# Separate PSUM banks for VectorE's and ScalarE's tiles in the attention loop of a three-block kernel

## The edit

Before, each new tile, of whichever reader, took the pair of banks whose last fill lay longest ago (least recently used), out of all three pairs; a tile of 512 columns or fewer took the single bank unless one of the last three fills had been there. After, while the loop runs, the ring that VectorE reads (`first` is true) has the first two pairs, for its narrow tiles too, and the ring that ScalarE reads has the third pair, and for its narrow tiles the single bank or a half of the third pair. The `hold` of the `up` tiles, which made their pair count as filled one fill later, is gone. `shared` is never set in the kernel. Outside the loop wide tiles go by the same rule as before, without that `hold`, and narrow ones as before. The order in which TensorE issues is unchanged.

```diff
-    def place(self, pe, ring, n, wide, hold):
+    def place(self, pe, ring, n, wide):
         pairs = [(2 * k, 2 * k + 1) for k in range(len(self.wide))]
-        alone = 2 * len(self.wide)
+        alone = (2 * len(self.wide),)
+        if self.looping and not self.shared:
+            pairs = pairs[:2] if ring.first else pairs[2:]
+        halves = [(u,) for p in pairs for u in p]
         if wide:
             units = min(pairs, key=self.last)
-            bank = self.wide[units[0] // 2][:, :]
+        elif not self.looping:
+            units = min(halves + [alone], key=self.last)
+        elif ring.first and not self.shared:
+            units = min(pairs, key=self.last)[:1]
         else:
-            units = (alone,)
-            if self.looping and self.last(units) > self.now - 3:
-                units = min(pairs, key=self.last)[:1]
-            elif not self.looping:
-                units = min([(u,) for p in pairs for u in p] + [(alone,)], key=self.last)
-            u = units[0]
-            bank = self.single[:, :] if u == alone else self.wide[u // 2][:, u % 2 * 512:(u % 2 + 1) * 512]
+            units = alone if self.last(alone) < self.now - 2 else min(halves, key=self.last)
...
-            self.stamp[u] = self.now + hold
+            self.stamp[u] = self.now
...
-        D_RING = Ring(BANKS, sem("max_bank_full"), sem("max_bank_empty"))
-        A_RING = Ring(BANKS, sem("score_bank_full"), sem("score_bank_empty"))
+        D_RING = Ring(BANKS, sem("max_bank_full"), sem("max_bank_empty"), True)
+        A_RING = Ring(BANKS, sem("score_bank_full"), sem("score_bank_empty"), False)
...
-                bank = D_RING.fill(pe, f"{tag} up", wide=True, hold=1)
+                bank = D_RING.fill(pe, f"{tag} up", wide=True)
```

More of the change, by code:

```diff
@@ L138, in __init__ @@
         self.now = 0
-        self.looping = False
+        self.looping = self.shared = False
     def last(self, units):
         return max(self.stamp.get(u, -9) for u in units)
-    def place(self, pe, ring, n, wide, hold):
+    def place(self, pe, ring, n, wide):
         pairs = [(2 * k, 2 * k + 1) for k in range(len(self.wide))]
-        alone = 2 * len(self.wide)
+        alone = (2 * len(self.wide),)
+        if self.looping and not self.shared:
+            pairs = pairs[:2] if ring.first else pairs[2:]
+        halves = [(u,) for p in pairs for u in p]
         if wide:
             units = min(pairs, key=self.last)
-            bank = self.wide[units[0] // 2][:, :]
-        else:
-            units = (alone,)
-            if self.looping and self.last(units) > self.now - 3:
-                units = min(pairs, key=self.last)[:1]
-            elif not self.looping:
-                units = min([(u,) for p in pairs for u in p] + [(alone,)], key=self.last)
-            u = units[0]
-            bank = self.single[:, :] if u == alone else self.wide[u // 2][:, u % 2 * 512:(u % 2 + 1) * 512]
+        elif not self.looping:
+            units = min(halves + [alone], key=self.last)
+        elif ring.first and not self.shared:
+            units = min(pairs, key=self.last)[:1]
+        else:
+            units = alone if self.last(alone) < self.now - 2 else min(halves, key=self.last)
+        u = units[0]
+        if wide:
+            bank = self.wide[u // 2][:, :]
+        else:
+            bank = self.single[:, :] if units == alone else self.wide[u // 2][:, u % 2 * 512:(u % 2 + 1) * 512]
         need = {}
@@ L171, with __init__ @@
 class Ring(Turns):
-    def __init__(self, banks, full, empty):
+    def __init__(self, banks, full, empty, first):
         super().__init__()
-        self.banks, self.full, self.empty = banks, full, empty
+        self.banks, self.full, self.empty, self.first = banks, full, empty, first
         self.taken = 0
@@ L180, in __init__, with fill @@
         self.where = []
-    def fill(self, pe, name, turn="side", wide=False, hold=0):
+    def fill(self, pe, name, turn="side", wide=False):
         self.filled += 1
@@ L186, in fill @@
         self.turns.append(turn)
-        self.where.append(self.banks.place(pe, self, self.filled, wide, hold))
+        self.where.append(self.banks.place(pe, self, self.filled, wide))
         return self.where[-1]
```

## What the kernel has to compute

```python
def reference(x, ...):
    x = x + attn_a(_layernorm(x), ...)     # keys within 128 positions
    x = x + ffn(_layernorm(x), ...)        # causal attention, then up/silu/down with a gate
    x = x + attn_b(_layernorm(x), ...)     # attention over channels
    x = x + ffn(_layernorm(x), ...)        # the same F again
    return x
# attention of F, for b = 2, s = 1024, H = 16, hd = 8
a = jnp.einsum('bhqd,bhkd->bhqk', q, k) * hd ** (-0.5)
a = jax.nn.softmax(jnp.where(mask, -1000000000.0, a), axis=-1)
out = jnp.einsum('bhqk,bhkd->bhqd', a, v)
```

## The kernel as it stood

| | value |
|---|---|
| time, median of 3 runs | 1014.91 us (1006.94 to 1017.47) |
| the profiled execution's own time | 1021.61 us |
| its span | 1019.9 us |
| TensorE busy | 787.0 us (77%) |
| VectorE busy | 675.2 us (66%) |
| ScalarE busy | 470.4 us (46%) |
| GpSimd busy | 196.2 us (19%) |
| chain that ended last, by engine | PE 53%; DVE 29%; ACT 7%; issue 4%; SPq 4% |

### One profiled run, no edit

One profiled execution on the slowest core, in us unless ns is written; L12 is line 12 of the kernel. 1 busy time (PEld: TensorE's weight loads), 2 busy tenths in 40 slices (PEclk: granted clock), 3 DMA queues, 4 the chain that ended last, 5 costly groups with the idle time before them and its releaser, 6 DMA issues.

```text
span 1019.9 us, 17571 instructions
## 1 busy us (share of the span) xinstructions
PE 787.0 (77%) x7033; PEld 350.7 (34%) x7033; DVE 675.2 (66%) x1185; ACT 470.4 (46%) x600; POOL 196.2 (19%) x257
## 2 busy tenths in 40 slices
PE   3578898879577677778878877787887678877767
PEld 2144454433222222233433322434442223342235
DVE  7485464765678777777566776775578587667433
ACT  2324343335234466655344565443456554446731
POOL 7310600003000412111012151121111511201120
PEclk9787878989987999999998789998999898999987
DMA  2422410110310020110000012100100311010000
GB/s 63 109 62 76 134 29 21 33 33 1 94 48 25 22 75 24 32 32 17 1 17 1 3 62 64 30 3 3 31 2 1 92 34 32 1 33 3 22 1 21
DMA packets 45568, 35.39 MB, mean 35 GB/s; under 512 B 10760, under 2 KB 45232, under 8 KB 45360
## 3 DMA queue, kind: packets, MB, share of 16 engines
q1 hardware_dynamic: 43104, 33.34, 11.6%
q10 hardware_dynamic: 2384, 0.94, 0.5%
HBM read 23.37 MB, written 10.49 MB: 33 GB/s over the span
## 4 chain that ended last, share of the span: by engine, by line
PE 53%; DVE 29%; ACT 7%; issue 4%; SPq 4%; DMA 2%; ACTq 1%; POOL 0%; DVEq 0%
PE pv_bank L609 14%; DVE neg_max L1259 10%; DVE neg_max_low_keys L1259 7%; PE wide_bank L551 6%; PE wide_bank L579 6%; PE wide_bank L827 3%; ACT probs L1039 3%; PE wide_bank L559 3%; PE wide_bank L843 3%; SPq L1002 3%; PE wide_bank L586 2%; PE wide_bank L642 2%; PE wide_bank L782 2%; DVE stats L1277 1%; PE single_bank L650 1%
## 5 line engine op out<-in xcount | busy, mean ns | idle before, releaser
L1039 ACT ACTIVATE probs<-wide_bank 128x1024 f32<-128x1024 f32 (+2 forms) x392 | 360.6, 931 | 361.1 <-PE wide_bank L579 239.3
L1259 DVE TENSOR_REDUCE neg_max<-wide_bank 128x4 f32<-128x1024 f32 (+3 forms) x256 | 269.5, 1070 | 158.0 <-PE wide_bank L559 157.0
L609 PE MATMUL pv_bank<-probs,v_all 128*9 128x512 f32 (+3 forms) x2112 | 221.2, 494 | 37.0 <-ACT pv_t L1019 34.8
L579 PE MATMUL wide_bank<-q_rows,k_rows 64*128 64x512 bf16 (+3 forms) x1056 | 147.9, 327 | 76.6 <-DVE neg_max L1259 35.9
L551 PE MATMUL wide_bank<-k_rows,q_rows 62*128 62x256 bf16 (+3 forms) x1024 | 149.3, 334 | 51.8 <-DVE neg_max L1259 17.3
L1259 DVE TENSOR_REDUCE neg_max_low_keys<-wide_bank 128x2 f32<-128x1024 f32 x128 | 154.2, 1220 | 49.2 <-PE wide_bank L551 48.4
L1682 POOL TENSOR_SCALAR_AFFINE_SELECT probs<-probs 128x512 f32<-128x512 f32 x128 | 82.5, 647 | 513.7 <-ACT probs L1039 513.5
L551 PEld LDWEIGHTS wide_bank<-k_rows,q_rows 62*128 62x128 bf16 x1024 | 40.8, 96 | 218.4 <-issue 78.0
L579 PEld LDWEIGHTS wide_bank<-q_rows,k_rows 64*128 64x128 bf16 x1056 | 44.9, 97 | 160.9 <-issue 47.4
L609 PEld LDWEIGHTS pv_bank<-probs,v_all 128*9 128x9 f32 x2112 | 31.7, 89 | 117.3 <-issue 56.9
L559 PE MATMUL wide_bank<-causal_n,ident_by_half 64*128 64x128 bf16 (+2 forms) x768 | 56.4, 227 | 0.0
(11 more groups left out here) (252 smaller groups left out, 795.6 us busy)
## 6 DMA issues: line engine op xcount, KB each, us to landing
qk_parts<-qk_split SPq DMA_DIRECT2D x12, 768.0 KB, 3.9
q_rows<-qk_parts SPq DMA_DIRECT2D x96, 48.0 KB
k_rows<-qk_parts SPq DMA_DIRECT2D x92, 48.0 KB
q_rows<-qk_parts SPq DMA_DIRECT2D x96, 32.0 KB
k_rows<-qk_parts SPq DMA_DIRECT2D x92, 32.0 KB
q_rows<-qk_parts SPq DMA_DIRECT2D x96, 16.0 KB
q_rows<-neg_max_rows SPq DMA_DIRECT2D x96, 4.0 KB
b_qkv_w<-L_attn_b_w_qkv SPq DMA_DIRECT2D x1, 1536.0 KB, 6.3
```

The costliest lines, as they stand in the source:

```text
L579: mm = nc.tensor.matmul(bank[:, e, u * nq:(u + 1) * nq], KA[g.par][rows, i, kb * P:(kb + 1) * P], QA[g.par][rows, c, i, q0 - c * CH:q0 - c ...
L609: mm = nc.tensor.matmul(pv[j * VW:j * VW + HD + 1, at:at + nq], VALL[:, g.heads.start + j, kb, :], PR[:, j, own:own + nq], start=new, stop ...
L1039: nc.scalar.activation(dst, src, ACT.Exp, scale=HSCALE).then_inc(A_RING.empty, 1)
L1259: v.tensor_reduce(dst[:, :, pairs[0]:pairs[0] + ni, qb], src[:, :, :, 0:nk], AX.X, ALU.max, negate=True).then_inc(D_RING.empty, 1)
```

## Expected

It took TensorE's fixed issue order, stalling on two readers of its banks, now VectorE, as the bound. Terms of -20, +13 and +20 us summed to about +13 us: 1028 us, range 993 to 1065 us.

## Measured

New time over old: 1.056, so slower.

The kernel became slower: 1071.54 us (median of 4 runs, 1070.68 to 1073.22) against 1016.19 us for the kernel before (4 runs). The ratio is 1.056, 95% interval 1.048 to 1.064. The profiled execution had a span of 1071.5 us, before 1019.9 us. A few executions, of the kernel before too, ran in a slower state and are left out of every ratio; among them is the profiled one of the kernel with all narrow tiles put back (1292.94 us at a granted clock of 0.55), so its trace is not read.

The account below looks back on a forecast made before the run.

Parts of the forecast that it names:

- It gives VectorE no more depth: In the loop: two max tiles could be outstanding before too, so most of the 65 us wait reappears elsewhere.
- A gain of 20 us from score fills no longer waiting for VectorE: In the loop: of the 65 us score fills wait for VectorE, about 20 us gained where side work makes VectorE late.
- 13 us for the serial pair in dense stretches: Dense causal stretches: one pair for all score tiles costs 0.08 us a tile; about half of 320 tiles, 13 us.
- The pace before, taken as 1.45 us a tile: Dense causal stretches before the change: fourteen score tiles took 20.34 us, 1.45 us each, against about 1.53 after.
- Nothing in the windowed groups: Windowed stage: value products lie between all score tiles, so no cost was counted for the serial pair.
- 20 us for ScalarE's narrow tiles in the pair: Over the loop: ScalarE's narrow side tiles put a fill and a copy into the score tiles' chain, estimated 20 us.

## Looking back

### Why the prediction was wrong

It forecast slower, 1028 us with a range up to 1065; measured were 1071.54 us, a loss of 55 us where 13 were forecast. The direction held, the size did not, and the main term was missing.

The main cause is where the narrow tiles (512 columns or fewer) go, not the parting of the wide ones. Counted over the program's fills, VectorE reads 56 narrow tiles in the loop, 47 of them the row tiles that carry the maxima; before, 50 of the 56 had the single bank, and with the change all of them lie in its two pairs, among the max tiles. ScalarE's narrow tiles kept the single bank for 59 of 84, but the other 25 now all fall into the one pair of the score tiles, where before 26 were spread over three pairs. With the narrow tiles of both put back and the wide tiles still parted, the ratio to the kernel before fell from 1.056 to 1.015, some 42 us; with VectorE's alone put back to 1.035, with ScalarE's alone to 1.045. With both put back and the last of the 24 groups sharing all pairs, it was 1.006, no more than with all banks shared throughout (1.006). Which reader's narrow tiles weigh more is not settled: TensorE's idle time in the loop, 221.8 us after the change, was 210.9 us with VectorE's put back and 206.4 us with ScalarE's, and the first kernel was the faster one at a higher granted clock.

Step by step:

- *"It gives VectorE no more depth"*, that is, VectorE keeps two tiles outstanding as before and loses nothing: this is the step that failed. The change takes depth away. A wide tile needs both banks of a pair, so while a narrow tile holds one of VectorE's two pairs, one pair is left for max tiles, and the narrow tile itself waits until a max tile has been read. TensorE issues in a fixed order, so all behind it waits too. Max fills waited 45.2 us for maxima where they had waited 29.0, and row tiles 12.2 us where they had not waited for them at all. The prediction did not follow VectorE's narrow tiles through the new rule and counted no cost for them; with them alone put back, 2.1 points came back (about 21 us), max fills waited 34.5 us, and row tiles no longer waited for max tiles.
- *A gain of 20 us from score fills no longer waiting for VectorE*: the waits did vanish, 65 us of them, but in their place stood 66.2 us for Exps, 20.6 us for copies and the longer waits above. TensorE's idle time in the loop grew by 31.8 us. There was no gain in sum.
- *13 us for the serial pair in dense stretches*: the pace was forecast well, the number of tiles was not. In the dense causal groups without side work a group took 30.26 us after and 29.05 before, 0.06 us a tile where 0.08 was forecast. But only three of the sixteen causal groups besides the last are so dense, not half of them: that is under 4 us, an estimate from three times 1.21 us. It stayed with the narrow tiles put back and the last group shared (30.17 us in such a group at a full clock), and was no part of the loss in sum: in that kernel score fills waited 68.7 us for Exps, and groups 8 to 22 took 656.3 us against 654.8 before. The right direction of the forecast owes little to this term.
- *The pace before, taken as 1.45 us a tile*: this does not hold in the last group, which has no max tiles of a next group to make. Before, its 20 score tiles took 20.31 us, about 1.0 us each. After, they took 33.41 us. These 13.1 us were not in the sum; a fallen clock has a part in them. Sharing the banks in this group alone brought 11.7 us of them back in the trace, and 6.1 us in the median time of the kernel.
- *Nothing in the windowed groups*: they took 6.4 us more. TensorE's idle time there grew by 11.6 us, from 45.1 to 56.7, while its matmuls ran 5.2 us shorter at a granted clock of 0.90 in place of 0.86. Score fills waited 9.0 us there for ScalarE's copies, and with ScalarE's narrow tiles alone put back the idle time was 47.8 us, so most of the cost is of narrow tiles again.
- *20 us for ScalarE's narrow tiles in the pair*: right as a mechanism. Score fills waited 20.6 us for copies; putting these tiles back alone took 15.3 us off TensorE's idle time in the loop and brought 1.1 points, about 11 us, with an interval that overlaps that of the change.
- *The clock* had no term. Of the 51.2 us that the loop lost, 19.4 are longer busy time of TensorE for the same instructions. The granted clock was lower in places: in the last group it was 0.70 in place of 1.00, and in three groups with much side work (8, 17 and 21 counted from 0) it went from 0.88, 0.88 and 1.00 to 0.80, 0.82 and 0.93, and TensorE's busy time for the same instructions rose by 4.1, 4.2 and 3.3 us. How much of this is the change's doing is not settled, since the clock of such a group also differs between runs that differ little.

What stays open is the last 0.6%: the `hold` that is gone and the rule for a narrow tile's half were not tried apart from each other.

### What to carry to other kernels

When buffers are parted between readers, list every user of each part, the small and rare ones too: a narrow tile that takes half of a large buffer costs a whole slot of the reader's depth. In a fixed issue order a wait that is taken from one reader can come back at another, as it did here; price a partition by the sum of waits, and try it once with only the large tiles parted and once with only the small ones. Look also at the ends of a loop, where one of the two readers has nothing left to do and a fixed share of the banks lies idle.

### What the runs showed of the hardware

TensorE's granted clock fell without one long pause. In the second half of the last group it stood at 0.51, close to the lower of the two levels of 1.2 and 2.4 GHz, while in the first half it was 1.00 (windows of the kernel after):

```profile
993.17:1006.08 12.91, 8.18 (x85) 1.95 (x77) 3.17 (x6) 8.84 (x10) 2.64 (x5) 1.00 0.15 43
1006.08:1026.58 20.50, 15.16 (x72) 2.03 (x76) 0.00 (x0) 10.89 (x12) 1.91 (x3) 0.51 0.00 1
```

Before the fall TensorE had been busy for 8.18 of 12.91 us. Its waits for Exps had been between 0.3 and 0.9 us each, and the one right before the first longer matmuls, at 1007.16 us, was 1.12 us. In the kernel with VectorE's narrow tiles alone put back, whose last group has the same waits up to there, the clock fell at the same place, 14.0 us into the group, and was back two score tiles later, behind a wait of the same length:

```profile
982.73 0.61 PE L587 MATMUL wide_bank<-q_rows,k_rows 64*128 64x512 bf16 x2 [1.12 <-ACT probs L1047]
...
986.82 0.39 PE L587 MATMUL wide_bank<-q_rows,k_rows 64*128 64x512 bf16 x2 [1.12 <-ACT probs L1047]
```

With two more matmuls behind each score tile, and all else as in the change, the clock stayed at 1.00 and the group was 3.5 us faster than after the change. That short waits bring the clock down fits all three traces; why it came back in one of them and stayed down in another is open. The Trainium skill, in "TensorE: Matmul & The Clock Gate", section "A second HAM failure mode: psum-queue depth-cycling", tells of a kernel that cycles through PSUM banks and idles briefly between groups of matmuls, so that the clock swings between its two levels. The traces agree in part: score matmuls of 0.39 us became 0.61 us where no wait was longer than 1.12 us, and a swing back shows in the second kernel; here the waits were mostly those for one pair of PSUM banks.
